# Recurrence steps and state splits redistributed over the last 35 units, a second pair of banks for ten tile units, and an ending in two halves

## What was changed

Four things are changed. The number of steps of each unit becomes a table: 4 in units 3 to 5, 6 in units 6 to 11, 7 in units 12 to 25, 6 in units 26 to 31, 0 in the last three. The splits of the states of blocks 1, 2 and 3 move to other units. In odd units of 15 to 24 the tiles' gate and up products go to the banks Y[1] in place of U; the turning of h stays between the two tile products. And the end is done for two batch rows and then for the other two, with the last store cut in two on two queues.

```diff
--- before.py
+++ after.py
@@ -65,7 +65,6 @@
 
 
 SLOTTED = 6
-UNIT_STEPS = {"S": SLOTTED, "R": SLOTTED + 1}
 GROUPS = ((0, 1), (2, 3))
 CAP = 2 * COLS
 TILES = 23
@@ -80,6 +79,8 @@
 UNITS = ([("S", 0, g) for g in range(3)]
          + [("R", 2 * r // TILES, r) for r in range(len(GROUPS) * TILES // 2)]
          + [("S", j, g) for j in (1, 2, 3) for g in range(3)])
+UNIT_STEPS = (6, 6, 6, 4, 4, 4, 6, 6, 6, 6, 6, 6, 7, 7, 7, 7, 7, 7, 7, 7, 7, 7, 7, 7, 7, 7, 6, 6, 6, 6, 6, 6, 0, 0, 0)
+assert len(UNIT_STEPS) == len(UNITS)
 DENSE0 = BLOCKS * CH0
 PAIRS_OF_TILES = len(GROUPS) * TILES // 2
 assert len(GROUPS) * TILES == 2 * PAIRS_OF_TILES
@@ -305,6 +306,7 @@
         parked_out = [sem("parked_out0"), sem("parked_out1")]
         parked_back = [sem("parked_back0"), sem("parked_back1")]
         shared_added = sem("shared_added")
+        last_half_down = sem("last_half_down")
 
         CONSTS_MADE = BATCH + 3
 
@@ -313,7 +315,7 @@
         FIRST_TICK = 7
         TICKS0 = (BLOCKS - 1) * PAIRS - FIRST_TICK
 
-        UNITS_HELD = (0, 1, 2, 28, 29)
+        UNITS_HELD = (0, 1, 2, 28, 29, 30, 31)
 
         def tick_of(j, k):
 
@@ -423,8 +425,9 @@
             7: [("inputs", (3, 0, Y[1]))],
             8: [("inputs", (3, 2, Y[1]))],
             9: [("rank", (3, Y[1][1]))],
-            10: [("more_inputs", (4,)), ("scatter", (3, 0)), ("scatter", (3, 1))],
+            10: [("scatter", (3, 0)), ("scatter", (3, 1))],
             11: [("scatter", (3, 2)), ("scatter", (3, 3))],
+            12: [("more_inputs", (4,))],
             14: [("attend", (1, Y[1]))],
             25: [("attend", (2, Y[1]))],
             28: [("hold_gamma", (BLOCKS,))],
@@ -436,12 +439,16 @@
         UNIT_GAPS = {(5, 3): ("rows", (3, 0)), (5, 5): ("rows", (3, 1)),
                      (7, 0): ("input_copy", (3, 0, Y[1][0])), (7, 2): ("input_copy", (3, 1, Y[1][1])), (6, 4): ("exp", (7,)),
                      (8, 0): ("input_copy", (3, 2, Y[1][0])), (8, 2): ("input_copy", (3, 3, Y[1][1])),
-                     **{(1 + c, 3): ("states_head", (1, c)) for c in range(KH)},
-                     **{(1 + c, 5): ("states_tail", (1, c)) for c in range(KH)},
-                     **{(20 + c, 3): ("states_head", (2, c)) for c in range(KH)},
-                     **{(20 + c, 5): ("states_tail", (2, c)) for c in range(KH)},
-                     **{(30 + c, 2): ("states_head", (3, c)) for c in range(KH)},
-                     **{(30 + c, 4): ("states_tail", (3, c)) for c in range(KH)}}
+                     (0, 5): ("states_head", (1, 0)), (1, 1): ("states_tail", (1, 0)),
+                     **{(8 + c, 4): ("states_head", (1, c)) for c in range(1, KH)},
+                     **{(8 + c, 5): ("states_tail", (1, c)) for c in range(1, KH)},
+                     **{(15 + c, 4): ("states_head", (2, c)) for c in range(KH)},
+                     **{(15 + c, 5): ("states_tail", (2, c)) for c in range(KH)},
+                     (32, 0): ("states_head", (3, 0)), (32, 2): ("states_tail", (3, 0)),
+                     (32, 3): ("states_head", (3, 1)), (32, 4): ("states_tail", (3, 1)),
+                     (33, 0): ("states_head", (3, 2)), (33, 2): ("states_tail", (3, 2)),
+                     (33, 3): ("states_head", (3, 3)), (33, 4): ("states_tail", (3, 3))}
+        SPARE_UNITS = range(15, 25)
         COMBINED_BEFORE = (0, 16, 28)
         SORTER_MADE = 6
         UNIT_WOVEN = {3: ("norm", 3, 0, 2), 4: ("norm", 3, 12, 2), 7: ("route", 7, 0, 1), 8: ("route", 7, 6, 1),
@@ -502,7 +509,7 @@
 
         def steps_to(u):
 
-            return STEPS * TICKS0 + sum(UNIT_STEPS[UNITS[m][0]] for m in range(u))
+            return STEPS * TICKS0 + sum(UNIT_STEPS[:u])
 
         def group_of_pair(r):
 
@@ -511,6 +518,11 @@
         def pairs_of_groups(count, parity):
 
             return (-(-TILES * count // 2) + 1 - parity) // 2
+
+        def tile_bank(n, t):
+
+            u = n - DENSE0
+            return Y[1][t] if u in SPARE_UNITS and u % 2 else U[t]
 
         def tiles_of(table_):
 
@@ -722,11 +734,15 @@
                 sp.wait_ge(combined, K1 * BATCH * (j + 1))
                 sp.wait_ge(attended, 2 * min(j + 1, BLOCKS - 1))
                 for half in range(2):
+                    if (j, half) == (BLOCKS - 1, 1):
+                        break
                     sp.wait_ge(shared_added, 2 * j + half + 1)
                     sp.dma_start(out[2 * half:2 * half + 2, P * j:P * j + P, :].rearrange("b t d -> t b d"),
                                  xres[:, j, 2 * half:2 * half + 2, :]).then_inc(out_stored, 16)
 
-            sp.wait_ge(out_stored, 16 * 2 * BLOCKS)
+            sp.wait_ge(shared_added, 2 * BLOCKS)
+            sp.dma_start(out[2, P * (BLOCKS - 1):P * BLOCKS, :], xres[:, BLOCKS - 1, 2, :]).then_inc(out_stored, 16)
+            sp.wait_ge(out_stored, 16 * (2 * BLOCKS + 1))
 
 
         @block.tensor
@@ -840,7 +856,7 @@
                 slot, off = (REC + c, HIDDEN) if c < 2 else (REC + 2, (c - 2) * DIM)
                 return W[:, slot, part, off:off + DIM]
 
-            def attend(j, pair):
+            def attend(j, pair, halves=(0, 1)):
 
                 pe.wait_ge(states_out, KH * (j + 1))
                 onto = j == BLOCKS - 1
@@ -851,7 +867,8 @@
                     pe.wait_ge(u_copied, KH * BLOCKS)
                 elif j == 2:
                     pe.wait_ge(attended, 4)
-                for b in range(BATCH):
+                    pe.wait_ge(tile_gated, 2 * tile_pairs(DENSE0 + SPARE_UNITS[-1]))
+                for b in (2 * half + b for half in halves for b in range(2)):
                     n, bank_ = 0, pair[b // 2][:, b % 2 * DIM:(b % 2 + 1) * DIM]
                     for c in range(KH):
                         for sp_, wp in PRODUCTS:
@@ -1031,7 +1048,7 @@
                 pe.wait_ge(*gated_through(n - 1 if kind(n - 1) == "R" else n - 2))
                 product(U[a], KD).then_inc(up_done, 1)
 
-            def shared_down(n, j, g):
+            def shared_down(n, j, g, halves=(0, 1)):
                 a, rows, stop = n % 2, SHARED_ROWS[g] + (g == 0), g == 2
                 pe.wait_ge(hhead_done, dense_units(n + 1))
                 if g == 0:
@@ -1048,14 +1065,14 @@
                 for part in range(2):
                     if part:
                         pe.wait_ge(*tail_through(n))
-                    for b in range(BATCH):
+                    for b in (2 * half + b for half in halves for b in range(2)):
                         for m, (wp, ap) in enumerate(PRODUCTS):
                             if ap == part:
                                 last = nc.tensor.matmul(
                                     acc[b // 2][:, b % 2 * DIM:(b % 2 + 1) * DIM], act[ap][0:rows, a, b * P:(b + 1) * P],
                                     W[0:rows, SHARED_DOWN, wp, g * DIM:(g + 1) * DIM],
                                     start=g == 0 and m == 0 and b % 2 == 0, stop=stop and ap == 1, skip_group_check=True)
-                last.then_inc(down_done, 1)
+                last.then_inc(down_done if 1 in halves else last_half_down, 1)
 
             experts = {}
 
@@ -1071,16 +1088,21 @@
                         tiles_of(tile_expert)[:, 2 * r:2 * r + 2], engines=[mybir.EngineType.PE],
                         min_val=0, max_val=E1 - 1)
                     pe.wait_ge(xg_loaded[r % RING_XG], 32 * (r // RING_XG + 1))
-                if kind(n - 1) == "R":
+                if kind(n - 1) != "R":
+                    pe.wait_ge(*gated_through(n - 1))
+                elif tile_bank(n, t) is not tile_bank(n - 1, t):
+                    if n - DENSE0 == SPARE_UNITS[0]:
+                        pe.wait_ge(attended, 4)
+                    else:
+                        pe.wait_ge(tile_gated, 2 * (r - 2) + t + 1)
+                else:
                     pe.wait_ge(tile_gated, 2 * (r - 1) + t + 1)
-                else:
-                    pe.wait_ge(*gated_through(n - 1))
                 w = routed_gu[:, DS(experts[n][t], 1), :, :]
                 m = 0
                 for xp, wp in PRODUCTS:
                     for kd in range(KD):
                         at = (2 * kd + wp) * FE
-                        last = nc.tensor.matmul(U[t][:, 0:2 * FE], XG[r % RING_XG][:, t, xp * KD + kd, :],
+                        last = nc.tensor.matmul(tile_bank(n, t)[:, 0:2 * FE], XG[r % RING_XG][:, t, xp * KD + kd, :],
                                                 w[:, :, :, at:at + FE].rearrange("p o g n -> p (o g) n"),
                                                 start=m == 0, stop=m == 3 * KD - 1)
                         m += 1
@@ -1149,9 +1171,10 @@
                     tile_gate_up(n, 1)
                 downs(n - 2)
             n = DENSE0 + len(UNITS)
-            attend(BLOCKS - 1, Y[1])
-            downs(n - 2)
-            downs(n - 1)
+            for half in range(2):
+                attend(BLOCKS - 1, Y[1], (half,))
+                for m in (n - 2, n - 1):
+                    shared_down(m, *UNITS[m - DENSE0][1:], (half,))
 
 
```

(39 more changed lines are left out.)

## The computation

```python
x = L0_attn_x                                # (4, 512, 256)
xn = _layernorm(x)
x = x + L0_attn(xn, ...) + L0_ffn(xn, ...)   # linear attention; 16 experts, top 6
xn = _layernorm(x)
x = x + L1_attn(xn, ...) + L1_ffn(xn, ...)

# L1_attn: a recurrence over the 512 positions, state (4, 512)
u = einsum('bsd,hd->bsh', x, W_in) + b_in
s = tanh(u_t + s * gamma + beta)             # step t, kept for every t
y = einsum('bsh,dh->bsd', states, W_out) + b_out

# L1_ffn: 8 experts of 176, top 2, and a shared expert of 352
scores = softmax(x @ gate_weight.T); topk_w, topk_idx = top_k(scores, 2)
topk_w = topk_w / (sum(topk_w) + 1e-20)
y = sum_e cw[:, e] * ((silu(x @ w_gate[e].T) * (x @ w_up[e].T)) @ w_down[e].T)
y = y + (silu(x @ sw_gate.T) * (x @ sw_up.T)) @ sw_down.T
```

## The kernel as it stood

| what | value |
|---|---|
| time, median of 3 | 660.95 us |
| time of the profiled execution | 663.97 us |
| its span | 662.3 us |
| TensorE busy | 616.4 us (93%) |
| VectorE busy | 448.6 us (68%) |
| ScalarE busy | 366.3 us (55%) |
| mean granted clock | 0.981 |
| TensorE first reaches unit 3, unit 26 | 481.89 us, 612.69 us |

### One profiled run, no edit

How to read it: one execution, slowest core, us unless ns; L and a number is a source line. 1 busy time by engine, 2 the same in 40 slices (tenths; PEclk the granted TensorE clock), 3 DMA queues, 4 the chain that set the end, 5 groups by cost and what they waited for, 6 DMA issues and landing times. The chain is left out here.

```text
span 662.3 us, 12523 instructions
## 1 busy us (share of the span) xinstructions
PE 616.4 (93%) x3575; PEld 341.3 (52%) x3579; DVE 448.6 (68%) x1525; ACT 366.3 (55%) x1004; POOL 240.8 (36%) x256
## 2 busy tenths in 40 slices
PE   6999899999999998999999988999968899867997
PEld 2665444544444534444454434454546577646675
DVE  7883867657863676685478686467686566676575
ACT  2446355456446456566756756745646765654551
POOL 5246223132241225523224524223532172465272
PEclk8999999999999999999999999999978899999899
DMA  8103678773386353845545640506322345753133
GB/s 303 71 1 107 219 227 260 261 231 85 107 324 235 113 183 118 271 168 174 178 135 199 225 163 1 216 3 96 88 51 62 74 144 126 156 153 104 65 114 109
DMA packets 89531, 97.99 MB, mean 148 GB/s; under 512 B 29358, under 2 KB 80142, under 8 KB 89038
## 3 DMA queue, kind: packets, MB, share of 16 engines
q10 hardware_dynamic: 45328, 45.88, 21.3%
q1 hardware_dynamic: 38862, 36.95, 19.0%
q0 software_dynamic: 5280, 14.42, 7.2%
HBM read 27.96 MB, written 63.24 MB: 138 GB/s over the span
## 5 line engine op out<-in xcount | busy, mean ns | idle before, releaser
L1940 POOL TENSOR_TENSOR hl<-scr,hh 128x512 f16<-128x512 f32 (+2 forms) x91 | 105.4, 1158 | 277.6 <-ACT hh L1313 277.6
L1345 ACT ACTIVATE RING<-zbuf 128x16 f32<-128x16 f32 x512 | 111.0, 217 | 145.2 <-DVE zbuf L1787 140.3
L746 PE MATMUL G<-xT,W 128*128 128x512 f16 (+2 forms) x600 | 147.1, 381 | 7.8 <-ACT scr L1305 5.1
L746 PE MATMUL U<-xT,W 128*128 128x512 f16 (+2 forms) x600 | 146.4, 380 | 3.0 <-DVE scr L1802 3.0
L1787 DVE TENSOR_TENSOR_SCAN zbuf<-C,RING 128x32 f32<-128x32 f32 x339 | 74.5, 220 | 72.5 <-ACT RING L1345 72.1
L746 PEld LDWEIGHTS U<-xT,W 128*128 128x128 f16 (+3 forms) x600 | 61.3, 103 | 72.6 <-DVE scr L1802 4.5
L746 PEld LDWEIGHTS G<-xT,W 128*128 128x128 f16 (+3 forms) x600 | 60.5, 102 | 72.8 <-issue 6.3
L1003 PE MATMUL Y<-hh,W 128*128 128x512 f16 x352 | 90.3, 379 | 0.0
L1305 ACT ACTIVATE scr<-G 128x512 f32<-128x512 f32 (+2 forms) x100 | 58.9, 589 | 52.9 <-PE G L746 52.3
L1808 DVE TENSOR_TENSOR U<-U,CS 128x512 f32<-128x512 f32 x88 | 60.3, 686 | 38.3 <-PE U L746 31.9
L1313 ACT ACTIVATE hh<-scr 128x512 f16<-128x512 f32 (+2 forms) x100 | 61.9, 619 | 27.1 <-DVE scr L1802 27.0
(11 more groups left out here) (194 smaller groups left out, 837.0 us busy)
## 6 DMA issues: line engine op xcount, KB each, us to landing
xrows<-zeros ACTq DMA_DIRECT2D x13, 1280.0 KB, 5.7
yrows<-zeros ACTq DMA_DIRECT2D x10, 1536.0 KB, 6.0
stage<-weights SPq DMA_DIRECT2D x20, 384.0 KB
yrows<-zeros ACTq DMA_DIRECT2D x5, 1408.0 KB, 6.0
yrows<-scr POOLq DMA_DIRECT2D x46, 128.0 KB
xrows<-zeros ACTq DMA_DIRECT2D x5, 1152.0 KB, 5.2
stage<-weights SPq DMA_DIRECT2D x14, 256.0 KB
parked<-RING SPq DMA_DIRECT2D x1, 3520.0 KB, 12.0
```

The costliest lines, as they stand in the source:

```text
L746: last = nc.tensor.matmul(bank_, w(wp), act(ap), start=start and n == 0, stop=stop and n == count - 1)
L1345: nc.scalar.activation(RING[:, (t + 1) % RING_T, ::2], zbuf[:, 1::2], ACT.Tanh).then_inc(state_done, 1)
L1940: nc.gpsimd.tensor_tensor(hl[rows, a, :], h32[a][rows, :], hh[rows, a, :], ALU.subtract)\
```

## Measured

Change in run time: -0.6%.

| | before | changed |
|---|---|---|
| time, median of 13 runs | 661.94 us (660.6 to 664.66) | 657.98 us (655.94 to 661.08) |
| ratio, 95% interval | | 0.994 (0.9927 to 0.9954) |
| profiled execution, its span | 663.97, 662.3 us | 657.29, 655.6 us |
| TensorE, VectorE busy | 616.4, 448.6 us | 610.9, 447.3 us |
| mean granted clock | 0.981 | 0.990 |

The forecast was 652.2 us with a range of 648 to 656.5 us, so the side was right and the size was not. Beside the experiments the kernel before took 662.36 and 662.54 us (medians), so a difference between medians of different groups of runs can be off by about half a us from this alone. Every ratio is to the kernel before as timed beside that run.

What follows compares the result with a forecast made beforehand. VectorE, held by the recurrence of scan and tanh, was taken to bound the routed stretch, and TensorE the last nine shared units. Savings of 5 + 1.5 + 1.5 + 0.8 = 8.8 us gave 652.2 us, range 648 to 656.5.

Steps and rivals of the forecast that it cites:

- Nine steps and three splits are worth 5 us: Units 2 to 5: nine steps out of units 3 to 5 and three splits out of units 2 to 4 save 5 us.
- Units 6 to 11 are worth 1.5 us more: Units 6 to 11: taking six steps out saves 1.5 us, clock regained included.
- The banks alone bring little: Units 20 to 24: the first tile product starts early, but the turn behind it still waits for the same gated tile.
- Moving block 2's splits is worth 1.5 us: Units 20 to 24: block 2's splits leave for earlier units, which saves 1.5 us of this stretch's waits.
- The ending in halves is worth 0.8 us: After the last product: two last additions of 0.69 us become one half and the store is smaller, saving 0.8 us.
- the way to a slower kernel: TensorE waits about 5 us for the last states, another 5 us go to splits in units 15 to 18: 663 us; slower 0.05.
- In the last nine shared units TensorE never waits: Last nine shared units: TensorE has no waits and is the bound, so steps were moved there.

## Looking back

### Why the prediction had the side right and the size wrong

In what follows, a unit is one of the 35 pieces of work of the second layer, counted from 0; a step is one scan on VectorE and one tanh on ScalarE; a split turns a quarter of a block's states into an f16 head, made on ScalarE, and a tail, made on VectorE; attend is the product with these parts. Places are counted in the traces from TensorE's first product of unit 3.

**The main cause of the gain: three splits of block 1's states left units 2 to 4.** With only the splits of that block put back in units 1 to 4 the kernel took 661.53 us (ratio to the kernel before 0.9986), with the old numbers of steps put back as well 661.53 us (0.9993), and with neither 657.98 us (0.994). The splits are not all of it: with only the old numbers of steps put back it took 659.7 us (0.997), so by the medians about half of the gain needs the new steps too. In units 3 and 4 VectorE has the layer norm of block 3, and in the kernel before a split's tail of 1.78 us stood ahead of it and of the gated tile (L1820) that TensorE waited 3.9 us for:

```profile
483.14 0.22 DVE L1787 TENSOR_TENSOR_SCAN zbuf<-C,RING 128x32 f32<-128x32 f32 x1 [1.39 <-ACT RING L1345]
483.29 1.78 DVE L1690 SCALAR_TENSOR_TENSOR SH<-RING,SH 128x508 f16<-128x508 f32 x1
484.99 1.26 DVE L1671 TENSOR_TENSOR xres<-xres,Y 128x512 f32<-128x512 f32 x2
...
488.45 0.34 DVE L1820 TENSOR_TENSOR scr<-scr,U 128x176 f32<-128x176 f32 x1
```

The scan ahead of the tail had waited 1.39 us for a tanh, which stood behind the split's head of 1.07 us on ScalarE. With the splits out TensorE waited 1.2 us there; with only these splits put back, 3.9 us again.

**"Nine steps and three splits are worth 5 us": right in its place, wrong in the sum.** Unit 6 did come 5.1 us sooner after unit 3 (17.4 against 22.5 us). With the old steps and the splits out it came exactly as early; with the splits in, the new steps brought 1.1 us there (21.6 against 22.7 us). So the splits carry this lead, where the forecast worked out a price for the steps alone. And it put at nothing what the splits cost where they went, units 9 to 11: from unit 9 to unit 15 the changed kernel took 29.8 us, the one with only these splits put back 28.2 us. That is 1.6 us of the 5 us paid back.

**"Units 6 to 11 are worth 1.5 us more": seen in its place, not shown at the end.** With the splits in units 1 to 4 in both kernels, the stretch from unit 6 to unit 12 took 32.2 us with the old numbers of steps and 29.9 us with the new, but both kernels took 661.53 us. With the splits out, the old numbers of steps cost 1.7 us (659.7 against 657.98 us, with intervals that overlap), in a kernel that also had the splits two units earlier. The fifteen steps moved (the forecast speaks of some twelve) run in units 29 to 31, and part of their price shows in the ending: TensorE waited 0.43 us for tails there with the old numbers of steps, 1.4 us with the new.

**The step that failed: early leads were added up as if each came whole to the end.** The two terms above made 6.5 us; measured, they are 3.6 us (661.53 less 657.98 us). That is the largest miss, 2.9 us of 4.8 us between the predicted 8.8 us and the 4.0 us of the medians. Against the kernel with both put back the changed one still led by 5.8 us at unit 15 (65.4 against 71.1 us), but by 4.5 us at attend of block 2. In between VectorE waited 2.6 us for gathered rows, against 1.5 us, which fits the loss but wasn't tried alone. About 1 us more went in the ending, as above.

**"The banks alone bring little": held, but not shown for the reason given.** With all tiles in one pair of banks the kernel took 658.24 us against 657.98 us. The forecast's reason was that the turning of h between the two tile products waits for the same gated tile. From 545 to 600 us the turning waits in neither kernel. TensorE stands idle ahead of the first tile product instead, as long with one pair as with two (unit 19, one pair first):

```profile
567.13 1.07 PE L1105 MATMUL U<-W,BD 128*128 x6 [0.78 <-DVE scr L1863]
```

```profile
566.32 1.07 PE L1105 MATMUL Y<-W,BD 128*128 x6 [0.78 <-DVE scr L1863]
```

The second of these no longer asks for the tile just gated, and comes no sooner. What it did wait for stays open.

**"Moving block 2's splits is worth 1.5 us": failed.** With them back in units 20 to 23 the kernel took 657.3 us, against 657.98 us. A split is 1.08 us on ScalarE and 1.03 us on VectorE. I had taken units 15 to 18 to have room for it since TensorE waited at most 0.26 us a unit there, but the recurrence was nearly as full as TensorE: seven steps at 0.51 us from scan to scan are 3.6 us (an estimate) of the 3.9 us that such a unit took. Units 16 to 19 rose from 3.9 to 5.2 us each, and units 20 to 23 fell from 5.7 to 4.6 us. With head and tail one step apart the tail also waits for its head: 3.1 us for the four tails of units 15 to 18. The source line of the tails in the kernel before, and then in the changed one:

```profile
L1690 DVE SCALAR_TENSOR_TENSOR SH<-RING,SH x16: 1009/1021/1778, 379.5 to 646.0; 128x512 f16<-128x512 f32 x8, 128x508 f16<-128x508 f32 x8
...
  ACT SH L1249: 1.1, 2
```

```profile
L1716 DVE SCALAR_TENSOR_TENSOR SH<-RING,SH x16: 1015/1035/1055, 378.7 to 641.2; 128x512 f16<-128x512 f32 x8, 128x508 f16<-128x508 f32 x8
...
  ACT SH L1272: 6.1, 9
```

VectorE sat idle ahead of tails 1.1 us in two places before and 6.1 us in nine places after.

**"The ending in halves is worth 0.8 us": failed.** The ending in one piece took 658.03 us against 657.98 us. Behind the last product 1.3 us were saved, more than predicted. Ahead of it 1.2 us were lost. Work by halves needs the tail of the last unit but one after 2.6 us of attend instead of 5.2 us, and VectorE, which had taken over the late steps and two splits to a unit, gave it late: TensorE waited 0.86 us. With the old numbers of steps and the halves kept, this wait was 0.43 us, so the late steps have a share in it. The prediction named this lateness as the way to a slower kernel, at 5 us, and left it out of its own sum. It cost about as much as the halves saved.

**"In the last nine shared units TensorE never waits": misread.** In the trace of the kernel before it waited 2.5 us ahead of the first of them, unit 26, and it still does. No term of the sum rests on it.

### What to carry to other kernels

Look for room for a piece of work in the engine that sets the pace of the stretch, not in the waits of another engine: 0.26 us of TensorE's waits a unit said nothing of whether VectorE and ScalarE could take 1 us more. Where two serial pieces (a head and its tail) are threaded into a recurrence, keep them far enough apart that the second finds the first done. Count what a moved piece costs where it goes, and don't add leads gained early as if they came whole to the end: here 5.8 us at unit 15 were 3.6 us in the time. And when work is moved to the end of a kernel, check that an ending cut into parts doesn't ask for its last operands earlier than they come.

### What the runs showed that I had not expected

- The same program spreads widely: 13 executions of the changed kernel took 655.94 to 661.08 us, more than the change is worth. Those with a mean granted clock of 0.984 took 659.82 and 661.08 us, those with 0.992 took 655.94 to 658.73 us.
- One place of that spread is the start of unit 26, after 2.5 us in which TensorE waits. In the changed kernel's profile the clock stayed at 1.00 and unit 27 came 4.4 us later; in that with block 2's splits back it fell to 0.83, a share at 1.2 GHz, and unit 27 came 6.0 us later (before: 6.1 us). The window of 605 to 615 us, the changed kernel first:

```profile
605.00:615.00 10.00, 7.96 (x50) 5.72 (x51) 6.33 (x21) 5.22 (x17) 4.45 (x6) 1.00 0.23 79
```

```profile
605.00:615.00 10.00, 10.00 (x53) 6.68 (x53) 4.90 (x15) 4.40 (x15) 2.78 (x5) 0.83 0.17 58
```

  All six experiments' profiles show the slow start of unit 26 (5.7 to 6.1 us to unit 27), so the one profile without it flatters the change by about 1.5 us. The Trainium skill, "TensorE: Matmul & The Clock Gate", section "What's actually happening", says that one and the same kernel runs a different number of matmuls at the low clock from run to run. The thirteen runs of the changed kernel agree in that their granted clocks go from 0.984 to 0.992; the two windows here are of two kernels and don't show it by themselves.
- The kernel before also shows a slow stretch in unit 8, where the changed kernel shows none. After a wait of 1.64 us twelve products took 4.44 us there; in the changed kernel, and in the one with early steps and splits both put back, they took 2.75 us. So some 1.7 us of the lead that the two traces show between units 6 and 12 comes from the low clock, and isn't tied to the change by any run.

```profile
517.12 4.44 PE L746 MATMUL Y<-xT,W 128*128 128x512 f16 x12 [1.64 <-ACT RING L1240]
```

```profile
510.52 2.75 PE L762 MATMUL Y<-xT,W 128*128 128x512 f16 x12
```

- A split's tail takes 1.03 us for 128x512, while the late tail of a hidden activation, 120x512 from an unstrided source and by another operation, takes 0.68 us. What makes the difference wasn't tried.
